# Eight-core stack of adapted layers: x as one transfer ahead of all weights, row ids in two halves on other queues

## The edit

x is loaded in one transfer that SyncE issues first, followed by units 0 to 3. The lower 64 partitions of the row ids go through ScalarE's queue, with bias and mask behind them; the upper 64 through GpSimd's, where bias and mask were. VectorE waits for both halves. x is split first (in parts of two, two and four tiles), ahead of unit 0, and unit 0 is split in three parts instead of whole. There are 62 warming matmuls instead of 52. The gather of b0 waits for the first split part of x instead of for unit 0, and that of agu for unit 0 instead of for all of x.

```diff
--- before.py
+++ after.py
@@ -49,8 +49,8 @@
 F_BGU = [4, 6, 7, 9]
 
 
-X_PARTS = [(0, 2), (2, 4), (4, 6), (6, 8)]
-W_PARTS = [(0, 0, 8), (1, 0, 2), (1, 2, 5), (1, 5, 8), (2, 0, 8), (3, 0, 8)]
+X_PARTS = [(0, 2), (2, 4), (4, 8)]
+W_PARTS = [(0, 0, 2), (0, 2, 4), (0, 4, 8), (1, 0, 2), (1, 2, 5), (1, 5, 8), (2, 0, 8), (3, 0, 8)]
 OUT_DVE = [(0, 2), (2, 4)]
 OUT_ACT = [(4, 6), (6, 8)]
 OUT_ORDER = [0, 1, 4, 5, 2, 3, 6, 7]
@@ -97,7 +97,7 @@
 FOLD_A_AT = 15
 N_ZEROED = 8
 FIRST_ADD = 3
-WARM_UP = 52
+WARM_UP = 62
 WARM_BASE, WARM_STEP = 99, 365
 WIDE = range(KH - 1)
 HIDDEN_LAG = 2
@@ -179,8 +179,9 @@
         fold_a_ps = proj[1][:, 0:KH * RANK]
 
         ids_in = sem("ids_in")
+        ids_high_in = sem("ids_high_in")
         bias_mask_in = sem("bias_mask_in")
-        x_in = [sem(f"x_in{n}") for n in range(2)]
+        x_in = sem("x_in")
         first_in = [sem(f"first_in{u}") for u in range(2 * EARLY)]
         raw_in = [sem(f"raw_in{s}") for s in range(RAWS)]
         scaled_ids = sem("scaled_ids")
@@ -262,14 +263,10 @@
 
         @block.sync
         def _(sp):
-            sp.dma_start(ids_rule_sb[:], ids_rule).then_inc(ids_in, 16)
+            sp.dma_start(res[:], x).then_inc(x_in, 16)
             for u in range(2 * EARLY):
                 sp.dma_start(raw_unit(u), weights[u // 2][:, u % 2 * UNIT:(u % 2 + 1) * UNIT]
                              ).then_inc(first_in[u], 16)
-                if u == 0:
-                    for n in range(2):
-                        k = slice(n * KH // 2, (n + 1) * KH // 2)
-                        sp.dma_start(res[:, k, :], x[:, k, :]).then_inc(x_in[n], 16)
             for q in range(EARLY, N_LOADS):
                 s = q % RAWS
                 if q >= RAWS:
@@ -308,7 +305,7 @@
             for t in (warm_w, warm_x):
                 nc.gpsimd.iota(t[:], [[-WARM_STEP, t.shape[1]]], base=WARM_BASE, channel_multiplier=WARM_STEP,
                                allow_small_or_imprecise_dtypes=True).then_inc(warm_made, 1)
-            pool.dma_start(bias_mask_sb[:], bias_mask).then_inc(bias_mask_in, 16)
+            pool.dma_start(ids_rule_sb[GRP:P], ids_rule[GRP:P]).then_inc(ids_high_in, 16)
 
             nc.gpsimd.memset(bgu_rule[:, 0, :], BGU_PARTS).then_inc(bgu_ruled, 1)
             for n in range(BGU_PARTS):
@@ -322,9 +319,9 @@
             pool.wait_ge(zeroed, 3)
             nc.gpsimd.affine_select(unit_matrix[:], r_gate[:, 0:P].bitcast(F32), [[-1, P]], ALU.not_equal,
                                     1.0, base=0, channel_multiplier=1).then_inc(unit_made, 1)
+            pool.wait_ge(x_split, 1)
+            gather(G_B0, b_raw[0:GRP], b0)
             pool.wait_ge(split_done, split_count(0))
-            gather(G_B0, b_raw[0:GRP], b0)
-            pool.wait_ge(x_split, len(X_PARTS))
             gather(G_AGU, agu_raw[:], agu)
             pool.wait_ge(split_done, split_count(4))
             pool.wait_ge(rows_known, 2)
@@ -484,6 +481,8 @@
                     rounded(tail_act[0:TAIL, :], hidden[0:TAIL, f % 2, :]).then_inc(act_hi, 1)
                     rounded(tail_rows[0:TAIL, :], hidden[0:TAIL, f % 2, :]).then_inc(act_hi, 1)
 
+            act.dma_start(ids_rule_sb[0:GRP], ids_rule[0:GRP]).then_inc(ids_in, 16)
+            act.dma_start(bias_mask_sb[:], bias_mask).then_inc(bias_mask_in, 16)
             act.wait_ge(warm_set, 1)
             nc.scalar.activation(warm[:], warm[:], ACT.Silu)
 
@@ -491,14 +490,13 @@
                 k = slice(*X_PARTS[n])
                 rounded(xhi[:, k, :], res[:, k, :]).then_inc(x_hi, 1)
 
+            act.wait_ge(x_in, 16)
+            for n in range(len(X_PARTS)):
+                first_x_hi(n)
             for n in range(len(W_PARTS)):
                 if W_PARTS[n][0] == 2:
                     a0_hi()
                 first_hi(n)
-                if W_PARTS[n][2] == KH and W_PARTS[n][0] == 0:
-                    for part in range(len(X_PARTS)):
-                        act.wait_ge(x_in[2 * X_PARTS[part][0] // KH], 16)
-                        first_x_hi(part)
             b0_hi()
             round_rows(t0, T_0)
             unit_hi(RING)
@@ -706,6 +704,7 @@
             def find_rows():
 
                 dve.wait_ge(ids_in, 16)
+                dve.wait_ge(ids_high_in, 16)
                 nc.vector.tensor_tensor(row_of[:], ids_rule_sb[:, 0, :], ids_rule_sb[:, 1, :], ALU.mult
                                         ).then_inc(scaled_ids, 1)
                 dve.wait_ge(scaled_ids, 1)
@@ -718,13 +717,12 @@
                 nc.vector.tensor_tensor(bgu_rows[:], bgu_rows[:], bgu_rule[:, 1, :], ALU.add).then_inc(rows_known, 1)
 
             find_rows()
+            for n in range(len(X_PARTS)):
+                first_x_lo(n)
             for n in range(len(W_PARTS)):
                 if W_PARTS[n][0] == 2:
                     a0_lo()
                 first_lo(n)
-                if W_PARTS[n][2] == KH and W_PARTS[n][0] == 0:
-                    for part in range(len(X_PARTS)):
-                        first_x_lo(part)
             dve.wait_ge(bias_mask_in, 16)
             dve.wait_ge(zeroed, N_ZEROED)
             b0_lo()
```

## The computation

```python
x = x + (x @ W.T + b) + 2.0 * (x @ A0[i0]) @ B0[i0]                      # layer 0, 1024 -> 1024
gate = x @ Wg.T + 0.5 * (x @ Ag[i1].T) @ Bg[i1].T                        # layer 1, 1024 -> 2752
up   = x @ Wu.T + 0.5 * (x @ Au[i1].T) @ Bu[i1].T
act  = silu(gate) * up
x = x + act @ Wd.T + 0.5 * (act @ Ad[i1].T) @ Bd[i1].T                   # 2752 -> 1024
x = x + (x @ B2[i2].T) @ A2[i2].T                                        # layer 2, rank 16
x = x + (x @ B3[i3].T) @ A3[i3].T                                        # layer 3, rank 16
```

## Where the time went without the edit

| | |
|---|---|
| Time, median of 3 runs (lowest to highest) | 244.82 us (243.67 to 245.75) |
| Profiled execution: its own time | 245.31 us |
| Profiled execution: span of the slowest core, core 7 (all cores) | 243.5 us (240.5 to 243.5) |
| TensorE (PE) busy | 233.6 us, 96% of the span |
| VectorE (DVE) / ScalarE (ACT) busy | 159.7 us (66%) / 129.3 us (53%) |
| Chain that ended last, by engine | PE 86%, DMA 7%, ACT 2%, DVE 2% |
| Chain, DMA of b_raw / of raw (weights) | 4% / 3% |

### One profiled run, no edit

One profiled execution on the slowest core, in us unless ns is written; L12 is line 12 of the kernel. 1 busy time (PEld: TensorE's weight loads), 2 busy tenths in 40 slices (PEclk: granted clock), 3 DMA queues, 4 the chain that ended last, 5 costly groups with the idle time before them and its releaser, 6 DMA issues.

```text
span 243.5 us, 3546 instructions; the slowest of 8 cores (240.5 to 243.5 us)
## 1 busy us (share of the span) xinstructions
PE 233.6 (96%) x1390; PEld 207.0 (85%) x1390; DVE 159.7 (66%) x248; ACT 129.3 (53%) x213; POOL 18.9 (8%) x34
## 2 busy tenths in 40 slices
PE   7889999999999999999999999999999999999990
PEld 7868799888888888888888988889888888888980
DVE  1364999789866687657888657866856665554230
ACT  2454663678755665556776546755643333343020
POOL 8310110012500100000300000000000000000000
PEclk9999999999999999999999999999999999999996
DMA  4999487229995645554595554445564546500007
GB/s 92 272 279 339 174 286 273 63 118 264 324 314 196 227 178 172 175 172 172 190 323 180 174 175 172 172 172 174 174 192 166 183 172 229 183 1 0 3 0 172
DMA packets 7728, 44.43 MB, mean 182 GB/s; under 512 B 1104, under 2 KB 1104, under 8 KB 3360
## 3 DMA queue, kind: packets, MB, share of 16 engines
q1 hardware_dynamic: 6480, 40.13, 49.1%
q0 software_dynamic: 1088, 3.82, 5.6%
q10 hardware_dynamic: 144, 0.26, 0.5%
HBM read 43.16 MB, written 1.05 MB: 182 GB/s over the span
## 4 chain that ended last, share of the span: by engine, by line
PE 86%; DMA 7%; ACT 2%; DVE 2%; issue 0%; SPq 0%; DVEq 0%; ACTq 0%
PE acc L789 78%; PE proj L789 8%; DMA b_raw<-in_b,row_of 4%; DMA raw<-in_weights 3%; DVE wlo L552 1%; ACT whi L351 1%; DVE b_first L561 1%; ACT res L542 0%; ACT b_first L351 0%; DVE r_uv L644 0%; ACT rows_hi L351 0%; SPq L265 0%; DVE rows_sum L640 0%; DVEq L568 0%; ACTq L426 0%
## 5 line engine op out<-in xcount | busy, mean ns | idle before, releaser
L789 PE MATMUL acc<-x_both,whi 128*128 128x512 f32 (+1 forms) x400 | 136.5, 385 | 1.5 <-DVE x_both L552 1.3
L552 DVE TENSOR_TENSOR wlo<-raw,whi 128x1024 fp32r<-128x1024 f32 (+1 forms) x74 | 88.3, 1194 | 32.3 <-ACT whi L351 32.3
L789 PE MATMUL acc<-x_both,wlo 128*128 128x256 f32 x384 | 107.5, 280 | 0.0
L351 ACT ACTIVATE whi<-raw 128x1024 fp32r<-128x1024 f32 (+1 forms) x74 | 75.8, 1029 | 22.2 <-PE acc L789 13.3
L789 PEld LDWEIGHTS acc<-x_both,whi 128*128 128x128 f32 x400 | 73.9, 188 | 15.7 <-DVE wlo L552 1.4
L789 PEld LDWEIGHTS acc<-x_both,wlo 128*128 128x128 f32 x384 | 72.5, 189 | 1.3
L789 PE MATMUL acc<-act_both,whi 128*128 128x512 f32 (+1 forms) x189 | 59.6, 370 | 0.0
L789 PE MATMUL acc<-act_both,wlo 128*128 128x256 f32 x168 | 47.0, 280 | 0.0
L789 PEld LDWEIGHTS acc<-act_both,whi 128*128 128x128 f32 x189 | 34.1, 188 | 5.8
L789 PEld LDWEIGHTS acc<-act_both,wlo 128*128 128x128 f32 x168 | 31.7, 189 | 0.1
L351 ACT ACTIVATE x_both<-res 128x256 fp32r<-128x256 f32 (+1 forms) x20 | 9.0, 460 | 33.5 <-DVE res L667 16.7
(11 more groups left out here) (123 smaller groups left out, 162.4 us busy)
## 6 DMA issues: line engine op xcount, KB each, us to landing
raw<-in_weights SPq DMA_DIRECT2D x34, 1024.0 KB, 5.7
raw<-in_weights SPq DMA_DIRECT2D x4, 512.0 KB, 11.8
res<-in_x SPq DMA_DIRECT2D x2, 512.0 KB, 8.8
out_y<-res SPq DMA_DIRECT2D x3, 256.0 KB, 4.2
raw<-in_last_weights SPq DMA_DIRECT2D x1, 512.0 KB, 3.2
out_y<-res ACTq DMA_DIRECT2D x1, 256.0 KB, 4.5
bgu_raw<-in_bgu,bgu_rows POOLq DMA_INDIRECT x4, 7.7
ids_rule_sb<-in_ids_rule SPq DMA_DIRECT2D x1, 15.0 KB, 1.8
```

What stands on the lines that cost most here:

```text
L351: return nc.scalar.activation(dst, src, ACT.Copy, scale=scale)
L552: return nc.vector.tensor_tensor(dst, src, hi.bitcast(F32), ALU.subtract)
L789: return pe.matmul(dst, stationary, moving, start=start, stop=stop)
```

## On the chip

The edit cost 1.6% of the run time.

| | before | changed |
|---|---|---|
| Time, median | 245.28 us (4 runs) | 248.62 us (4 runs, 248.20 to 249.21) |
| Ratio | | 1.016 (95% interval 1.010 to 1.022) |
| Span of the slowest core | 243.5 us (core 7) | 247.4 us (core 2) |
| Span, mean of eight cores | 241.8 us | 245.7 us |
| First real matmul, mean of eight cores | 11.40 us | 14.05 us |

What follows compares the result with a forecast made beforehand. The prediction took the first matmul on unit 4 as the bound: TensorE's own work reaching it near 26.3 us, unit 4 ready near 26.5 through b0's gather. The sum was about 0, giving 244.9 us, range 243.2 to 247.2.

Steps and rivals of the forecast that it cites:

- half the rows, so an earlier landing: Row ids' upper half on GpSimd's queue: half of its rows, issued at about 1.4, should land near 6.5 us, not 7.9.
- The prediction's strongest rival: Start, GpSimd's queue: ids' upper half takes 7.9 us, unit 4 starts 2.5 us late, 247.4 us; slower by over 1%: 0.14.
- the time move by as much as the first matmul on unit 4: From 26.58 us on waits stay on TensorE, so only that matmul's shift moves the time; sum about 0.
- 12.3 was forecast for it: First real matmul: x near 9.2, unit 0 near 11.3, rounding 0.4 and subtracting 0.5 us; about 12.3, 1.2 later.
- 26.3 to 26.5: Start of unit 4: TensorE alone would reach it near 26.3 us; its split would be ready near 26.5.
- do about balance, as forecast: Ahead of unit 4: first matmul 1.2 us later, stalls of about 0.8 gone, warming no limit; sum about 0.

## Afterwards

### Why the prediction was wrong

The prediction was 244.9 us, in a range of 243.2 to 247.2; the changed kernel took 248.62, 1.6% more than before.

**Main cause.** The row ids no longer go ahead of everything. Before, 15 KB ahead of all loads landed in 1.8 us; now, on the slowest core, the lower half lands with x and the upper half 9.3 us after its issue, at 10.75 us instead of 2.6. VectorE's split of x and both gathers hang on them. With the ids put back ahead, and all else of the change kept, the kernel took 1.0026 of before; with the ids alone moved in the kernel before, it took 1.0138. Together, 0.26% and 1.38% make up the 1.6%, within the intervals.

**Step that failed: half the rows, so an earlier landing.** The prediction took the 7.9 us of a 5 KB transfer on GpSimd's queue, behind one weight transfer, and let half the rows land at 6.5 us. On the eight cores the upper half took 8.2 to 10.0 us: half the rows were no faster. The lower half, on a queue of its own, landed 0.1 to 0.2 us after the 1 MB of x on all eight cores, and the whole ids on that queue likewise (7.4 us beside x's 7.2). That queue is not slow in itself: with the ids ahead of x again, the 5 KB of bias and mask on it, issued at 0.76 us and so 0.42 us ahead of x, landed in 1.9 to 2.4 us. What counted was the data issued at the same time or ahead, not the size or the queue. This agrees with the Trainium skill, "DMA: Bandwidth & Descriptors", section "Issuing engines are not separate DMA queues", by which transfers of all engines run on the same 16 DMA engines, and another issuing engine saves only issue time. The same page of the Trainium skill, in its section "Queues, rings and completion order", has each DMA engine drain a whole packet of one queue before it turns to the next. On the slowest core x moved in pieces of 8 KB, and of the ids, issued on ScalarE's queue at 0.76 us, none had begun to move by 5.3 us, when 112 of x's 128 pieces had; whether one engine's whole share of x is a packet in the page's sense, no run here shows.

**What followed from it, in sizes.** The prediction had a0 issued near 7.3 us and b0 near 10.6; they were issued at 11.5 and 15.0 on the slowest core, for GpSimd clears its buffers between the two. The prediction's strongest rival had the ids' upper half take the full 7.9 us, a0 go out near 10 and b0 near 13, and unit 4 start 2.5 us late, for 247.4 us. It had the right origin, with too small a delay and a chance of 0.14 for all slower outcomes; but it let b0 hold unit 4, and in the changed kernel TensorE waited for b0 on none of the eight cores.

**A step that was missing, and the one that bound.** For the first real matmul the prediction added rounding and subtracting to the landing of x and put the ids at nothing. But VectorE works out the row numbers ahead of x in its program, so the late ids held up the split of x: on the slowest core ScalarE rounded it from 7.36 us on, VectorE subtracted only from 11.54 on. The first real matmul started at 14.05 us in the mean, not at 12.3, and on the slowest core the granted clock was at 0.50 from there to nearly 18 us, after 3.94 us of idling. Of the 3.8 us by which unit 4 came later, 2.65 are this later start (14.05 instead of 11.40 us) and 1.1 a longer way from there, with the stretch at the lower clock on seven cores and a wait for a0 on three. Yet neither could be won back by itself: with the row numbers worked out after x the first matmul started at 12.08 and the kernel was no faster (1.0246 of before), and with 90 warming matmuls the clock stayed at its upper level and it was no faster either (1.0221). In the first TensorE then waited 2.8 to 5.0 us for a0 on all eight cores, in the second up to 2.0 us on seven.

**Behind a0 stood b0.** With the row numbers after x, and a0's work moved behind units 2 and 3 besides, TensorE waited for what comes with b0 instead (1.0215), and b0 itself was in 2.35 us later than in the changed kernel. With the ids alone moved in the kernel before, the first matmul came 1.05 us later and unit 4 2.85 us, so there the larger part of the loss came behind the start. All of these hang on one thing, the ids; while they stayed late, each of the three remedies uncovered a next wait.

**What held.** The prediction had the time move by as much as the first matmul on unit 4: that moved by 3.8 us in the mean, and the mean span by 3.8. With the ids ahead and the rest of the change kept, the first real matmul started at 12.19 us (12.3 was forecast for it), unit 4 at 26.37 (26.3 to 26.5), and the time at +0.26%: x first, the later unit 0 and the longer warming do about balance, as forecast. b0's gather did not gain from waiting for x's first part instead of unit 0: it was issued at 10.1 us in the mean so, and at 9.7 before.

**Left open.** What the late gathers would cost if x were split in time and the gathers came no later than in the changed kernel, no run shows. Unit 4 started at least 5.5 us after b0 in all of these traces; in the changed kernel that would be 28.3 us of the 29.72, so b0 alone would have cost some 2.3 of the 3.8 us. This is an estimate from the traces.

### What to carry to other kernels

A few kilobytes on which a chain of gathers depends belong ahead of the megabytes, not beside them on another queue: here that was worth 1.4%. Size such a transfer by what is issued with or before it, not by its own size. Before undoing one of several waits, find what they all hang on: three remedies that each removed or shortened a real wait gained nothing, since the next wait had the same origin, and in two of them the gathers came later besides.

### What the runs showed of the hardware that was not expected

- A 7.5 KB transfer issued within 0.01 us of a 1 MB one on another queue landed 0.1 to 0.2 us after it on all eight cores.
- A faster start elsewhere may slow a gather: where the next 1 MB of weights was issued 0.7 us ahead of b0's gather instead of 1.7 us behind it, b0 was in at 25.12 us instead of 22.77. That the one caused the other was not tried by itself.
- 90 warming matmuls instead of 62 kept the granted clock at 1.00 through the stretch where it had been 0.50, and the kernel was no faster.
